# Two graph blocks in one program: weight preparation moved between engines, and constant matrix products in the first and last pipeline steps

**Profiler page.** How to read it: one execution, slowest core, us unless ns; L and a number is a source line. 1 busy time by engine, 2 the same in 40 slices (tenths; PEclk the granted TensorE clock), 3 DMA queues, 4 the chain that set the end, 5 groups by cost and what they waited for, 6 DMA issues and landing times.

```text
span 2770.2 us, 94614 instructions
## 1 busy us (share of the span) xinstructions
PE 2635.9 (95%) x29184; PEld 1815.0 (66%) x29184; DVE 2632.7 (95%) x9943; ACT 1987.9 (72%) x7563; POOL 1306.8 (47%) x1686
## 2 busy tenths in 40 slices
PE   0799999999999999999999999999999999999995
PEld 0466666666666666666666666666666666666663
DVE  8599999999999999999999999999999999999994
ACT  1277777777777777777777777777777777777775
POOL 0155455454454454544544545545445445454442
PEclk9999999999999999999999999999999999999997
DMA  3266555455455555554555555545555555455553
GB/s 115 46 103 120 109 108 121 103 114 115 105 118 111 107 117 107 113 116 105 117 110 107 120 107 109 120 103 116 113 106 119 110 108 118 105 117 113 105 111 73
DMA packets 917516, 301.99 MB, mean 109 GB/s; under 512 B 830563, under 2 KB 917478, under 8 KB 917478
## 3 DMA queue, kind: packets, MB, share of 16 engines
q1 hardware_dynamic: 916758, 301.51, 51.5%
q10 hardware_dynamic: 720, 0.01, 0.0%
HBM read 74.86 MB, written 25.17 MB: 36 GB/s over the span
## 4 chain that ended last, share of the span: by engine, by line
PE 92%; DVE 4%; issue 2%; DMA 1%; POOL 0%; ACT 0%; SPq 0%; DVEq 0%; POOLq 0%; ACTq 0%
PE bank L1142 26%; PE bank L1144 25%; PE bank L1143 25%; PE bank L1179 12%; PE bank L1205 3%; DVE k_lo L890 1%; PE bank L1172 1%; PE bank L1159 1%; DVE bounds L726 0%; DMA hT<-h_split 0%; DMA oT<-o_split 0%; DVE wd_raw L1055 0%; DVE wd_lo L736 0%; DVE w_sum L1053 0%; POOL prob_hl L509 0%
## 5 line engine op out<-in xcount | busy, mean ns | idle before, releaser
L1142 PE MATMUL bank<-wd_hi,hT 128*128 128x384 f16 x2304 | 754.3, 327 | 78.3 <-DMA hT<-h_split 78.3
L509 POOL TENSOR_TENSOR prob_hl<-prob,prob_hl 128x384 f16<-128x384 f32 x512 | 540.5, 1056 | 503.8 <-ACT prob_hl L645 503.7
L1143 PE MATMUL bank<-wd_lo,hT 128*128 128x384 f16 x2304 | 753.0, 327 | 0.0
L1144 PE MATMUL bank<-wd_hi,hT 128*128 128x384 f16 x2304 | 752.9, 327 | 0.0
L602 ACT ACTIVATE prob<-score_neg,shifted_top 128x128 f32<-128x128 f32 x1536 | 499.3, 388 | 113.0 <-DVE shifted_top L856 113.0
L909 DVE CUSTOM_DVE_ANT_0 score_neg<-bank,adj_s,scl 128x128 f32<-128x128 f32 x1536 | 453.8, 343 | 2.7 <-issue 2.6
L612 ACT ACTIVATE score_junk<-score_neg 128x128 f32<-128x128 f32 x1536 | 450.5, 298 | 0.0
L473 POOL TENSOR_TENSOR rstd<-var,half_neg 128x1 f32<-128x1 f32 x256 | 158.2, 618 | 513.5 <-DVE var L752 513.5
L1142 PE MATMUL bank<-hT,wm_hi 128*128 128x128 f16 x2304 | 395.4, 220 | 0.0
L1143 PE MATMUL bank<-hT,wm_hi 128*128 128x128 f16 x2304 | 395.3, 220 | 0.0
L1144 PE MATMUL bank<-hT,wm_lo 128*128 128x128 f16 x2304 | 395.1, 220 | 0.0
(11 more groups left out here) (162 smaller groups left out, 7249.4 us busy)
## 6 DMA issues: line engine op xcount, KB each, us to landing
x_in<-in_x SPq DMA_DIRECT2D x128, 192.0 KB, 2.6
x_res<-in_x SPq DMA_DIRECT2D x128, 192.0 KB, 2.7
out<-out_sb SPq DMA_DIRECT2D x128, 192.0 KB, 2.0
adj_in<-in_adj_turned SPq DMA_DIRECT2D x128, 64.5 KB, 2.0
adj_late<-in_adj SPq DMA_DIRECT2D x128, 64.0 KB, 2.3
pT<-prob_hl SPq DMA_TRANSPOSE x512, 2.9
hT<-h_split SPq DMA_TRANSPOSE x384, 2.7
wd_raw<-in_w_digcn SPq DMA_DIRECT2D x6, 576.0 KB, 7.7
```

The costliest lines, as they stand in the source:

```text
L509: pool.tensor_tensor(prob_hl[:, r, 1], prob[:, r], prob_hl[:, r, 0], ALU.subtract).then_inc(prob_lo_made[r], 1)
L1142: pe.matmul(out_ap, a_hi, b_hi, start=first, stop=False)
L1143: pe.matmul(out_ap, a_hi, b_lo, start=False, stop=False)
L1144: return pe.matmul(out_ap, a_lo, b_hi, start=False, stop=last)
```

**Old kernel.**

| what | value |
|---|---|
| time, median of 3 | 2771.78 us (2769.89 to 2774.5) |
| profiled execution: its own time, its span | 2772.27 us, 2770.2 us |
| busy, share of the span | PE 95%, DVE 95%, ACT 72%, POOL 47% |
| the chain of work that ended last | PE 92%, DVE 4%, issue 2%, DMA 1% |
| all the weights landed | about 20 us from the start |
| first weight read by DVE; scales made | 6.50 us; 41.3 us |
| ACT, one activation of 128x384 from SBUF to fp16 | 0.52 us (L572) |
| ACT, the same with a sum (L593), and the read of the sum | 0.52 us, and 0.19 us |
| granted TensorE clock, 80 to 100 and 100 to 120 us | 0.83, 0.91 of full |
| granted clock from 2690 us on, in stretches of 20 us | 0.91, 0.83, 0.79, 0.59 |

**Computes.**

```python
h = relu(layernorm(x))
for l in range(2):                              # two DiGCN layers
    a = softmax(h @ h.T / sqrt(384))
    delta = a * adj
    attn = delta / (delta.sum(-1) + 1e-10)
    hl, hs, hr = h @ wl[l].T + bl[l], h @ ws[l].T + bs[l], h @ wr[l].T + br[l]
    ctx = (attn * upper) @ hl + diag(attn) * hs + (attn * lower) @ hr
    h = relu((ctx - ctx.mean()) / sqrt(ctx.var() + 1e-12) * g[l] + beta[l])
x = x + h
h = relu(layernorm(x))
q, k, v = h @ wq.T, h @ wk.T, h @ wv.T + bv     # 12 heads of 32
a = q @ k.T * 384 ** -0.5 + adj                 # per head; an all-zero row gives no attention
x = x + (softmax(a) @ v) @ wo.T + bo
```

**Modification.** The centring of the six DiGCN weights goes from DVE to ACT, after DVE has taken each maximum, and the scale's need is doubled to cover it. DVE does the first graph's sums, norm and low half ahead of the pipeline (ACT, POOL and SP likewise), and the low halves of the six weights behind it; those of the four head weights are made at the end of DVE's first step. The four head weights share one semaphore. `keep_busy` puts 12 products of constants ahead of eight of PE's tasks, in the steps in which a graph is missing at one end of the pipeline.

```diff
@@ ACT
+            def centre_weight(n):
+                raw = weight(wd_raw, wm_raw, n)
+                act.wait_ge(weight_in[n], 16)
+                for c in range(C):
+                    ins = act.activation(score_junk[:, c].rearrange("p c n -> p (c n)"), raw[:, c, :], ACT.Copy, accum_out=w_sum[:, n, c:c + 1])
+                ins.then_inc(w_centre_step, 1)
+                act.wait_ge(w_centre_step, 3 * n + 1)
+                act.activation(w_mean_neg[:, n, :], w_sum[:, n, :], ACT.Copy, scale=-1.0 / D).then_inc(w_centre_step, 1)
+                act.wait_ge(w_centre_step, 3 * n + 2)
+                act.wait_ge(bounds_made, n + 1)
+                for c in range(C):
+                    ins = act.activation(raw[:, c, :], raw[:, c, :], ACT.Identity, bias=w_mean_neg[:, n, c:c + 1])
+                ins.then_inc(w_centre_step, 1)
...
+            for n in range(3 * L):
+                centre_weight(n)
+            h_hi_of(0, ln0_step[3], Graph(0, 0, B - 1))
             act.wait_ge(scales_made, 1)
+            act.wait_ge(w_centre_step, 9 * L)
             for n in range(n_weights):
                 split_high(n)
@@ DVE
                     digcn_ctx(0, t)
-
-            def centre_weight(n):
-
-                raw = weight(wd_raw, wm_raw, n)
-                own(dve.tensor_reduce(w_sum[:, n, :], raw, X_AXIS, ALU.add))
-                own(dve.tensor_scalar(w_mean_neg[:, n, :], w_sum[:, n, :], -1.0 / D, None, ALU.mult))
-                own(dve.tensor_tensor(raw, raw, w_mean_neg[:, n, :].unsqueeze(2).broadcast_to([128, C, D]), ALU.add))
+                if t.first():
+                    for n in range(3 * L, n_weights):
+                        split_low(n)
...
+            g0 = Graph(0, 0, B - 1)
+            input_sums(g0)
+            mean_var_of(0, ln0_step[0], ln0_step[1], g0)
+            outer_var(0, ln0_step[1], ln0_step[2], g0)
             for n in range(3):
                 weight_max(n)
+            normalise(x_in[:, 0, :], 0, 0, ln0_step[3], g0)
...
-            for n in range(n_weights):
-                split_low(n)
-
...
             dve.tensor_scalar(bv_b[:, :], bv_b[:, :], val_v, None, ALU.mult).then_inc(prepared, 1)
+            h_lo_of(0, g0)
+            for n in range(3 * L):
+                split_low(n)
             dve.wait_ge(prepared, 1)
             run_pipeline(dve, step)
@@ PE
+            def keep_busy(bank):
+
+                for _ in range(12):
+                    pe.matmul(bank[:, 400:512], bias_one[:, :], bias_one[:, 0:112], start=True, stop=True)
...
+                    if not (t.exists() and t.back(5).exists()):
+                        keep_busy(banks[6])
                     weigh_by_probs(g5)
...
+                    if not (t.exists() and t.back(5).exists()):
+                        keep_busy(banks[1])
                     weigh_values(1, g2)
...
+                    if not (t.exists() and t.back(5).exists()):
+                        keep_busy(banks[7])
                     pe.wait_ge(h_turned[0], t.turned())
                     node_values(0, SELF, t)
...
+                    if not (t.exists() and t.back(5).exists()):
+                        keep_busy(banks[0])
                     graph_scores(0, t)
...
+                    if not (t.exists() and t.back(5).exists()):
+                        keep_busy(banks[4])
                     project_out(g5)
...
+                    if not (t.exists() and t.back(5).exists()):
+                        keep_busy(banks[7])
                     project_qk(0, g3)
...
+                    if not (t.exists() and t.back(5).exists()):
+                        keep_busy(banks[5])
                     weigh_values(0, t)
...
+                    if not (t.exists() and t.back(5).exists()):
+                        keep_busy(banks[5])
                     graph_scores(1, g1)
```

More of the change, by code:

```diff
@@ L227, in two_gnn_blocks @@
         spread_in, bias_bounds_made, bias_bounds_shared = sem("spread_in"), sem("bias_bounds_made"), sem("bias_bounds_shared")
-        weight_in, small_in = [sem(f"weight_in{n}") for n in range(n_weights)], sem("small_in")
+        weight_in, heads_in, small_in = [sem(f"weight_in{n}") for n in range(3 * L)], sem("heads_in"), sem("small_in")
         x_loaded = [sem("x_loaded0"), sem("x_loaded1")]
@@ L237, in two_gnn_blocks @@
         scale_step, scales_made, prepared = sem("scale_step"), sem("scales_made"), sem("prepared")
+        w_centre_step = sem("w_centre_step")
         w_split_hi, w_split_lo = sem("w_split_hi"), sem("w_split_lo")
@@ L397, in _ @@
                 sp.dma_start(wm_raw[:, w, :, :],
-                             w_mha[w].rearrange("(c p) e -> p c e", p=128)).then_inc(weight_in[3 * L + w], 16)
+                             w_mha[w].rearrange("(c p) e -> p c e", p=128)).then_inc(heads_in, 16)
             small = [(bias0_b[:, w, :], b_digcn[0, w]) for w in range(3)]
@@ L424, in step @@
                 if t.exists():
-                    turn_h(0, val_done[0][RIGHT], t)
+                    if not t.first():
+                        turn_h(0, val_done[0][RIGHT], t)
                 if g5.exists():
@@ L437, in step @@
                     store(g5)
+            turn_h(0, val_done[0][RIGHT], Graph(0, 0, B - 1))
             sp.wait_ge(bias_split, 1)
@@ L523, in step @@
                 if t.exists():
-                    rstd_of(0, t, ln0_step[2])
+                    if not t.first():
+                        rstd_of(0, t, ln0_step[2])
                 if g3.exists():
@@ L544, in step @@
                     probs_lo(1, g4)
+            rstd_of(0, Graph(0, 0, B - 1), ln0_step[2])
             pool.wait_ge(bias_bounds_made, len(spread))
@@ L661, in step @@
                 if t.exists():
-                    h_hi_of(0, ln0_step[3], t)
+                    if not t.first():
+                        h_hi_of(0, ln0_step[3], t)
                 if g2.exists():
@@ L958, in step @@
                 if t.exists():
-                    input_sums(t)
+                    if not t.first():
+                        input_sums(t)
                 if g4.exists():
@@ L962, in step @@
                 if t.exists():
-                    mean_var_of(0, ln0_step[0], ln0_step[1], t)
+                    if not t.first():
+                        mean_var_of(0, ln0_step[0], ln0_step[1], t)
                 if g3.exists():
@@ L966, in step @@
                 if t.exists():
-                    outer_var(0, ln0_step[1], ln0_step[2], t)
+                    if not t.first():
+                        outer_var(0, ln0_step[1], ln0_step[2], t)
                 if g4.exists():
@@ L970, in step @@
                 if t.exists():
-                    normalise(x_in[:, t.parity, :], 0, 0, ln0_step[3], t)
+                    if not t.first():
+                        normalise(x_in[:, t.parity, :], 0, 0, ln0_step[3], t)
                 if g2.exists():
@@ L984, in step @@
                 if t.exists():
-                    h_lo_of(0, t)
+                    if not t.first():
+                        h_lo_of(0, t)
                 if g3.exists():
@@ L1048, in step @@
                     digcn_ctx(0, t)
-            def centre_weight(n):
-                raw = weight(wd_raw, wm_raw, n)
-                own(dve.tensor_reduce(w_sum[:, n, :], raw, X_AXIS, ALU.add))
-                own(dve.tensor_scalar(w_mean_neg[:, n, :], w_sum[:, n, :], -1.0 / D, None, ALU.mult))
-                own(dve.tensor_tensor(raw, raw, w_mean_neg[:, n, :].unsqueeze(2).broadcast_to([128, C, D]), ALU.add))
+                if t.first():
+                    for n in range(3 * L, n_weights):
+                        split_low(n)
             def weight_max(n):
-                dve.wait_ge(weight_in[n], 16)
                 if n < 3 * L:
-                    centre_weight(n)
+                    dve.wait_ge(weight_in[n], 16)
+                else:
+                    dve.wait_ge(heads_in, 16 * 4)
                 absmax(bounds[:, n:n + 1], weight(wd_raw, wm_raw, n).rearrange("p c e -> p (c e)")).then_inc(bounds_made, 1)
+            g0 = Graph(0, 0, B - 1)
+            input_sums(g0)
+            mean_var_of(0, ln0_step[0], ln0_step[1], g0)
+            outer_var(0, ln0_step[1], ln0_step[2], g0)
             for n in range(3):
                 weight_max(n)
+            normalise(x_in[:, 0, :], 0, 0, ln0_step[3], g0)
             dve.wait_ge(spread_in, 16 * len(spread))
@@ L1092, in _ @@
             dve.wait_ge(bounds_shared, 1)
-            dve.tensor_reduce(need[:, 0:L], bound_all[:, 0:3 * L].rearrange("p (l w) -> p l w", l=L), X_AXIS, ALU.max)
+            own(dve.tensor_reduce(need[:, 0:L], bound_all[:, 0:3 * L].rearrange("p (l w) -> p l w", l=L), X_AXIS, ALU.max))
             own(dve.tensor_copy(need[:, L:L + 4], bound_all[:, 3 * L:n_weights]))
-            own(dve.tensor_tensor(need[:, :], need[:, :], least[:, :], ALU.max))
+            dve.scalar_tensor_tensor(need[:, 0:L], need[:, 0:L], 2.0, least[:, 0:L], ALU.mult, ALU.max)
```

(1 more changed line is left out.)

**After the run.** Run time went down by 0.63%.

The changed kernel takes 2754.41 us (median of 4 runs, 2752.62 to 2756.59); the kernel before, with its runs beside it, takes 2771.61 us. The ratio is 0.9937, 95% interval 0.992 to 0.9954: 17.2 us, or 0.62%, faster. The profiled execution took 2756.59 us, its span is 2754.9 us.

What follows compares the result with a forecast made beforehand. PE is full mid-run and unchanged there, so only the start, one DVE chain, and the filling and draining steps can move. 2771.8 - 30 + 5.4 + 2.5 gives about 2749 us, range 2739 to 2759 us.

Steps and rivals of the forecast that it cites:

- PE would start about 30 us earlier, near 41 us: Start of the kernel: PE's first product, at 70.82 us before, comes about 30 us earlier through a shorter DVE chain.
- 16.2 us of removed work: DVE's chain at the start: centring six weights, sum 1.35 us and add 1.36 us each, leaves DVE for ACT.
- 13.4 us off the start: DVE's chain at the start: low halves of four head weights (5.4 us) and six others (8 us) leave it.
- The first graph's early normalisation: Start of the kernel: the first graph's normalisation runs early, worth 2 us.
- ACT would be nearly level: Start: ACT, centring some 22 us from 6.5 us, is ready near 30 us; DVE's maxima and weights' arrival end about 26.
- 5.4 us would come back: End of DVE's first step: the head weights' low halves stand ahead of the second graph's sums, costing 5.4 us again.
- The constant products would cost 2 to 3 us net: Filling and draining steps on PE: 40 blocks of twelve products, exposed time less clock gain, net 2 to 3 us.
- The price of a block: On PE: twelve products of 112 columns take 0.6 us at full clock, or 1.1 us cold.
- the 12 blocks named as exposed: Steps four and five, where PE is nearly full: up to 12 blocks are exposed, 4 to 6 us.
- most of the other blocks would fall into idle time: Filling and draining steps: most blocks fall into PE's idle time, with idle stretches of 5 to 7 us behind most.
- a warmer clock: First steps and drain on PE: a higher clock gives back 1 to 3 us, no more.
- The rival named in the prediction: All blocks exposed at the cold price, 45 us, eats the 25 us gain, ending at 2792 us; slower given 0.02.

**Why the prediction was right about the start and short on the constant products.**

The prediction was 2749 us in a range of 2739 to 2759, and the kernel took 2754.4. The main cause of the gain is that the chain of DVE ahead of PE's first product became 30.4 us shorter (70.82 to 40.42 us), of which 24.1 us were left when the second graph began; about 8.5 us of that were given back by the constant products. A step below is one pass of the program, with up to six graphs in it; a block is one group of twelve constant products. Differences between kernels are good to 1 to 2.5 us, as the kernel before itself took 2769.1 to 2771.6 us beside them; a second figure in brackets compares each kernel with its own runs of the kernel before. The traces are of one execution each. Term by term:

- *PE would start about 30 us earlier, near 41 us.* It started at 40.42 us. With the centring alone put back on DVE it started at 54.73 us, 14.3 us later, and the kernel took 14.0 us more (15.0), so the centring is the largest term in the time. The prediction had 16.2 us of removed work; part of it had filled waits for arriving weights and for a maximum shared by POOL. With all ten low halves put back ahead, PE started 14.8 us later and the kernel took 9.0 us more (11.6); the prediction had 13.4 us off the start, 5.4 of them back later. Of the 30.4 us this leaves 30.4 - 14.3 - 14.8 = 1.3 us for all else, if the two add up. The first graph's early normalisation, forecast at 2 us, was not tried alone, and the times are not exact enough to show it. That ACT would be nearly level held: it was free of the centring at 27.1 us, and the scales came at 28.1 us.
- *5.4 us would come back with the head weights' low halves at the end of the first step.* They did. Moved to DVE's wait for PE in the second step, they left 1.31 us of that wait unused, the second graph's sums came 6.5 us earlier, and the kernel took 2748.82 us, 5.6 us less (3.1).
- *The constant products would cost 2 to 3 us net.* This is the step that failed: the term was too small. All of them taken out, the kernel took 2745.9 us, 8.5 us less (7.6); added alone to the kernel before, they cost 9.7 us. The price of a block was right (0.59 us at full clock, forecast 0.6), and the 12 blocks named as exposed were: with them the fourth and fifth step, in which PE is full, took 2.8 and 3.3 us longer than without, about 6 us against a forecast of 4 to 6 us. Two other parts of the term were wrong. The first is that most of the other blocks would fall into idle time, with idle stretches of 5 to 7 us behind them. After its first product PE of the kernel before had only three waits of 5 us and more, 7.1 us ahead of the second graph and 6.4 and 5.2 us in the last 20 us. Outside the two full steps the pipeline's filling took 2.3 us more with the products, 1.1 us of it in the third step, which holds five blocks (3.0 us) and had 2.7 us of idle time for PE. The second is the 1 to 3 us that a warmer clock was to give back. The clock did rise (80 to 100 us: 0.91 without the products, 1.00 with them), but no step became shorter by it: the third, most of which lies there, took 17.9 us with them and 16.8 us without. What the rise alone was worth was not measured; an estimate for the third step is some 0.5 us, the 3.0 us of its blocks less the 1.4 us of idle time that they filled and the 1.1 us by which it grew. In the fourth and fifth step of the kernel before the clock was at full in any case. The half-speed stretches of the first two graphs stayed. The last block of the first step stands ahead of PE's long wait: PE then sat idle 11.8 us and began the second graph at half speed all the same.
- *The drain.* With the products in the last steps alone the kernel took 2745.26 us, against 2745.9 us with none, so there they cost nothing that can be measured and bring nothing. The profiled drain was 113.1 us long with products at both ends and 109.5 us with the same products in the drain alone. One wait of 1.65 us for a transposing DMA makes part of that difference. It is more than chance in one trace: the five profiled kernels with products at both ends had drains of 111.7 to 113.6 us, the three without products in the first steps 108.8 to 109.9 us. Why stays open.

The rival named in the prediction, that every block is exposed at its cold price of 45 us, was far off: most blocks ran at full clock, and 28 of the 40 stood outside the two full steps.

The spacing of the products at full clock agrees with the Trainium skill: "TensorE: Matmul & The Clock Gate", section "Wait — 56ns, not 53.3ns?", has the start-to-start of products at full clock as the columns divided by 2.4 GHz and about 2.5 ns on top. For 112 columns that is an estimate of 49 ns; the trace has 0.59 us for twelve, 49 ns each, from the start of a block to the start of what follows it in the timeline of PE of the changed kernel:

```profile
70.22 0.76 PE L1181 MATMUL bank<-bias_one 128*128 128x112 f16 x12
70.81 0.22 PE L1174 MATMUL bank<-hT 128*128 128x128 f16 x1
```

**What to carry to other kernels.**

Ahead of a loop, find the engine whose chain the first product waits for, and move its work to an engine that waits, or behind the first transfer; then look where the moved work comes to stand, as 5.4 us put between two tasks of the same chain came straight back and were free in a wait one step later. Products that only keep the matrix engine busy have a price wherever that engine is already full: count the blocks in the steps that are full (here 12 blocks of 0.59 us, 6 of the 8.5 us), and leave the others out too unless a run shows that they pay, as none did here. Whether a block at the end of a wait, and not ahead of it, would pay was not tried.

**What the runs showed of the hardware.**

A higher granted clock came with no shorter time. In the last 88 us the granted clock was 0.02 to 0.08 higher in each part with the constant products, and the kernel's time was the same, 2745.26 against 2745.9 us. The products take time on PE themselves, so this shows the two together and not what the clock alone is worth. And a block at the head of a wait did not carry the clock across it: after 11.8 us of idle time PE spaced its products of 384 columns by 0.32 us, the half speed of 1.2 GHz, for 5.4 us, with a block ahead of the wait as without one (12.5 us idle, then half speed for 5.4 us). The second graph's first and last wide products in the timeline of PE of the kernel without the blocks:

```profile
64.03 0.48 PE L1174 MATMUL bank<-wd_hi,hT 128*128 128x384 f16 x1 [12.46 <-DMA hT<-h_split]
64.31 0.52 PE L1175 MATMUL bank<-wd_lo,hT 128*128 128x384 f16 x1
64.63 0.52 PE L1176 MATMUL bank<-wd_hi,hT 128*128 128x384 f16 x1
...
69.11 0.52 PE L1175 MATMUL bank<-wd_lo,hT 128*128 128x384 f16 x1
69.43 0.52 PE L1176 MATMUL bank<-wd_hi,hT 128*128 128x384 f16 x1
69.75 0.25 PE L1174 MATMUL bank<-hT 128*128 128x128 f16 x1
69.84 0.22 PE L1175 MATMUL bank<-hT 128*128 128x128 f16 x1
69.89 0.22 PE L1176 MATMUL bank<-hT 128*128 128x128 f16 x1
```

The starts of the wide ones, of 384 columns, stand 0.32 us apart to the end; those of the narrow ones that follow, of 128 columns, soon stand 0.05 to 0.06 us apart, which is full speed. The Trainium skill, "TensorE: Matmul & The Clock Gate", section "What's actually happening", says that the throttled state is the default and activity releases it; by that rule the second graph starts slow after such a wait, and the trace agrees.
